# A graph transformer on one core: linears loaded a stage early, roots a step ahead, and PSUM operands in the edge stages

**Profile.** How to read it: one execution, slowest core, us unless ns; L and a number is a source line. 1 busy time by engine, 2 the same in 40 slices (tenths; PEclk the granted TensorE clock), 3 DMA queues, 4 the chain that set the end, 5 groups by cost and what they waited for, 6 DMA issues and landing times. The chain is left out here.

```text
span 3746.9 us, 63640 instructions
## 1 busy us (share of the span) xinstructions
PE 2153.5 (57%) x12612; PEld 1819.5 (49%) x12612; DVE 2030.4 (54%) x5057; ACT 1836.5 (49%) x6727; POOL 2034.8 (54%) x2064
## 2 busy tenths in 40 slices
PE   1567536565565655656466716655655656665556
PEld 1444325455555555555344415555555555555434
DVE  6576525555555555556355516555555555555376
ACT  0016515555555555556455505555555555555554
POOL 4205556665665665664255565665666656665066
PEclk7559957777777777777577757776677777677655
DMA  4418744444444444443455544444444444444411
GB/s 107 84 61 326 279 126 142 138 142 136 139 139 139 139 139 140 143 141 105 136 209 189 220 120 142 140 139 137 138 139 139 140 136 138 142 138 135 121 48 34
DMA packets 427378, 529.03 MB, mean 141 GB/s; under 512 B 71242, under 2 KB 342156, under 8 KB 414613
## 3 DMA queue, kind: packets, MB, share of 16 engines
q0 software_dynamic: 102144, 327.28, 27.8%
q1 hardware_dynamic: 293720, 183.50, 17.0%
q10 hardware_dynamic: 31248, 15.75, 1.6%
HBM read 393.41 MB, written 150.71 MB: 145 GB/s over the span
## 5 line engine op out<-in xcount | busy, mean ns | idle before, releaser
L1267 POOL DMA_INDIRECT g_rows<-node_kv,g_ids x1568 | 1565.0, 998 | 1009.4 <-issue 441.8
L1498 PE MATMUL g_ps_sum<-g_hot,g_rows 128*128 128x128 f32 x3136 | 610.2, 353 | 587.5 <-ACT acc L1437 372.4
L1498 PEld LDWEIGHTS g_ps_sum<-g_hot,g_rows 128*128 128x128 f32 x3136 | 541.7, 258 | 643.4 <-ACT acc L1437 396.0
L1437 ACT ACTIVATE acc<-acc,g_gained,g_scale x1568 | 607.2, 387 | 421.6 <-issue 405.5
L1517 PE MATMUL g_ps_q<-g_qw,g_hot_t 128*128 128x128 f32 x3136 | 642.0, 377 | 93.8 <-DMA g_qw<-node_q 41.3
L1517 PEld LDWEIGHTS g_ps_q<-g_qw,g_hot_t 128*128 128x128 f32 x3136 | 588.7, 283 | 107.7 <-DMA g_qw<-node_q 42.1
L1301 DVE TENSOR_TENSOR g_rows<-g_rows,g_ps_q 128x512 f32<-128x512 f32 x448 | 275.2, 614 | 585.3 <-remote 332.5
L1428 ACT ACTIVATE g_gained<-g_ps_sum,g_scale 128x1 f32<-128x1 f32 x1568 | 389.0, 248 | 326.0 <-issue 286.0
L1432 ACT ACTIVATE acc<-g_ps_sum 128x127 f32 x1568 | 420.1, 268 | 118.9 <-issue 112.8
L1506 PE MATMUL g_ps_hot<-ident,g_hot_t 128*128 128x128 f32 x1568 | 319.7, 332 | 107.9 <-issue 70.3
L1442 ACT ACTIVATE g_hot<-g_ps_hot 128x512 f32<-128x512 f32 x448 | 235.3, 526 | 205.1 <-remote 136.4
(11 more groups left out here) (249 smaller groups left out, 3271.3 us busy)
## 6 DMA issues: line engine op xcount, KB each, us to landing
g_qw<-node_q SPq DMA_DIRECT2D x1568, 64.0 KB
g_rank_row<-edge_rank SPq DMA_DIRECT2D x114, 448.0 KB
g_rows<-node_kv,g_ids POOLq DMA_INDIRECT x1568
node_h<-n_norm SPq DMA_DIRECT2D x112, 64.0 KB
n_h<-node_h ACTq DMA_DIRECT2D x14, 512.0 KB, 7.3
node_agg<-n_agg SPq DMA_DIRECT2D x24, 256.0 KB, 3.3
node_rows<-node_x SPq DMA_DIRECT2D x2, 1792.0 KB
node_q<-l_blank_q SPq DMA_DIRECT2D x1, 3200.0 KB
```

The source lines that it names most:

```text
L1267: g_.indirect_dma_start(out=rows[j][:, g, :], out_offset=None, in_=scratch["kv"][:, :], in_offset=bass.IndirectOffsetOnAxis(ap=ids[half][: ...
L1437: a.activation(at, at, ACT.Identity, scale=scale[j % 2][:, 0, g:g + 1], bias=gained[g % 2][:, :]).then_inc(s["joined"], 1)
L1498: ins = t.matmul(ps_sum[k % 2][:, g % FOUR, :], rows[j][:, g, D:2 * D], hot[j][:, g, :], start=True, stop=True)
```

**Old kernel.**

| | us |
|---|---|
| median of 3 runs (3736.59 to 3771.29) | 3755.02 |
| the profiled execution, time | 3748.68 |
| its span | 3746.9 |
| TensorE busy in the span | 2153.5 (57%) |
| GpSimd | 2034.8 (54%) |
| VectorE | 2030.4 (54%) |
| ScalarE | 1836.5 (49%) |

**Reference program.**

```python
def gt_layer(x, src, dst, ntype, etype, Wk, Wq, Wv, Wa, pri, Watt, Wmsg, skip, g, b):
    k = typed_linear(x, ntype, Wk).reshape(n, H, HS)      # y = x @ W[type]
    q = typed_linear(x, ntype, Wq).reshape(n, H, HS)
    v = typed_linear(x, ntype, Wv).reshape(n, H, HS)
    k_j, q_i, v_j = (k[src], q[dst], v[src])
    kw = rel_apply(k_j, etype, Watt)                      # per head and relation
    a = (kw * q_i).sum(-1) * pri[:, etype].T / SQRT_D
    ex = jnp.exp(a - jax.ops.segment_max(a, dst, num_segments=n)[dst])
    alpha = ex / (jax.ops.segment_sum(ex, dst, num_segments=n)[dst] + 1e-16)
    m = rel_apply(v_j, etype, Wmsg)
    agg = jax.ops.segment_sum(alpha[..., None] * m, dst, num_segments=n)
    out = jax.nn.silu(typed_linear(agg.reshape(n, HID), ntype, Wa))
    al = jax.nn.sigmoid(skip[ntype])[:, None]
    return layernorm(out * al + x * (1.0 - al)) * g + b

h = jnp.maximum(_layernorm(x), 0.0)
x = x + (gt_layer(gt_layer(h, ...), ...) @ Wff + bff)     # two layers
```

**Modification.**

`Wk`, `Wv`, `Wq` and `Wa` get buffers that live for the whole kernel; SyncE loads them during the edge stage in front (ScalarE, in the list stage, for the first). Skip, gain and shift are loaded in the list stage. In the node stages the loads of h (and, in the last, of the small vectors and x) are issued by SyncE, behind the stores of the sums but for the first h. The steps in front of the normalisation go one tile further ahead, and ScalarE takes the root one step before VectorE inverts it. In the edge stages the node numbers of the comparison, the forward scans and the reciprocal stand in PSUM, and TensorE turns the tiles' ends only after alpha.

```diff
+def load_linears(engine, c, weights, l):
+    if l < L:
+        for n, name in enumerate(("Wk", "Wv", "Wq")):
+            engine.dma_start(c["w_all"][:, :, n, :], weights[name][l].rearrange("t i o -> i t o")).then_inc(c["w_in"], 16)
+    if l > 0:
+        engine.dma_start(c["wa_all"][:, :, :], weights["Wa"][l - 1].rearrange("t i o -> i t o")).then_inc(c["w_in"], 16)
...
 # node_stage, sync
                         load(a_d[:, k * ABOUT:k * ABOUT + n, :], agg[k % 4][:, 0:n, :], a_out[k % 4])
+                        if k == 0:
+                            load(h[:, 0:TL, :], tiles(scratch["h"], 0), rows_in[0])
+                    for n in range(1, LOADS):
+                        load(h[:, n * TL:(n + 1) * TL, :], tiles(scratch["h"], n), rows_in[n])
+                if last:
+                    load(gain_in[:, :], weights["ln_g"][l - 2:l - 1, :].to_broadcast([P, D]), s["w_small"])
...
+                    load(xr[:, :, :], scratch["rows"].rearrange("(t p) d -> p t d", p=P), s["xr"])
...
 # node_stage, vector: gate, mix, statistics, moments and variances of i + 7 (were i + 6), linear_of of i + 9 (was i + 8)
 # node_stage, scalar: all dma_start gone
-                    if real(i + 2) and (i + 2) % 4 == 0:
-                        root((i + 2) // 4)
+                    if real(i + 3) and (i + 3) % 4 == 0:
+                        root((i + 3) // 4)
...
-                    if real(i + 7) and not first:
-                        silu(i + 7)
+                    if real(i + 8) and not first:
+                        silu(i + 8)
...
 # edge_stage
+        fwd, upto, number_ps = ps_a[0:GH, 2 * P:3 * P], ps_a[0:GH, 3 * P:4 * P], ps_a[:, 2 * P - 1:2 * P]
+        inverse = fwd
...
                 ranks(0, 0)
+                load_linears(sp, c, weights, l + 1)
                 over(sp, batch, None)
...
-                    v.tensor_scalar(hot_t[u][:, :, :].rearrange("p g e -> p (g e)"), rank_row[u][:, :], c["number"][:, 0:1], None,
+                    v.tensor_tensor(hot_t[u][:, :, :].rearrange("p g e -> p (g e)"), rank_row[u][:, :], number_ps.to_broadcast([P, G * P]),
                                     ALU.is_equal).then_inc(s["hot_t"], 1)
...
-                    v.reciprocal(upto[:, :], total[:, :]).then_inc(s["chain"], 1)
+                    v.reciprocal(inverse[:, :], total[:, :]).then_inc(s["chain"], 1)
...
                         pe.wait_ge(s["ends"], 2 * mid[0] + 2)
+                        pe.wait_ge(s["alpha"], mid[0] + 1)
                         t.matmul(ends_ps, c["head_of_row"][:, :], ends[:, :, :].rearrange("p a g -> p (a g)"), start=True, stop=True).then_inc(s["ends_ps"], 1)
-                        pe.wait_ge(s["alpha"], mid[0] + 1)
```

More of the change, by code:

```diff
@@ L75, in constants @@
     c["relations_in"] = sem("relations_in")
+    c["w_in"] = sem("weights_in")
+    c["w_all"], c["wa_all"] = sb("w_all", [P, TN, 3, D]), sb("wa_all", [P, TN, D])
+    c["skip"] = [sb(f"skip{l}", [P, TN]) for l in range(L)]
+    c["gain"], c["shift"] = ([sb(f"{n}{l}", [P, 1]) for l in range(L)] for n in ("gain", "shift"))
     c["ident"] = sb("ident", [P, P])
@@ L83, in constants @@
     c["type_iota"] = sb("type_iota", [P, TN])
-    c["type_iota_i"] = sb("type_iota_i", [P, P], I32)
     c["number_i"], c["number"] = sb("number_i", [P, 1], I32), sb("number", [P, 1])
     made, copied = sem("constants_made"), sem("constants_copied")
-    with nc.Block() as block:
+    with nc.sbuf_tensor("iota_i", [P, P], I32) as iota_i, nc.Block() as block:
         @block.gpsimd
@@ L91, in _ @@
             g.memset(c["ones"][:, :], 1.0).then_inc(made, 1)
-            g.iota(c["type_iota_i"][:, :], [[1, P]], base=0, channel_multiplier=0).then_inc(made, 1)
+            g.iota(iota_i[:, :], [[1, P]], base=0, channel_multiplier=0).then_inc(made, 1)
             g.iota(c["number_i"][:, :], [[0, 1]], base=0, channel_multiplier=1).then_inc(made, 1)
@@ L117, in _ @@
             nc.vector.tensor_copy(c["number"][:, :], c["number_i"][:, :]).then_inc(copied, 1)
-            nc.vector.tensor_copy(c["row"][:, :], c["type_iota_i"][:, :]).then_inc(copied, 1)
-            nc.vector.tensor_copy(c["type_iota"][:, :], c["type_iota_i"][:, 0:TN]).then_inc(copied, 1)
+            nc.vector.tensor_copy(c["row"][:, :], iota_i[:, :]).then_inc(copied, 1)
+            nc.vector.tensor_copy(c["type_iota"][:, :], iota_i[:, 0:TN]).then_inc(copied, 1)
             nc.vector.tensor_reduce(c["head_of_row"][:, :],
@@ L296, in _ @@
                                                 weights["pri"][l, hd:hd + 1, :].to_broadcast([HS, R])).then_inc(c["relations_in"], 16)
+                        nc.scalar.dma_start(c["skip"][l][:, :], weights["skip"][l:l + 1, :].to_broadcast([P, TN])).then_inc(c["relations_in"], 16)
+                        nc.scalar.dma_start(c["gain"][l][:, :], weights["ln_g"][l].rearrange("(d o) -> d o", o=1)).then_inc(c["relations_in"], 16)
+                        nc.scalar.dma_start(c["shift"][l][:, :], weights["ln_b"][l].rearrange("(d o) -> d o", o=1)).then_inc(c["relations_in"], 16)
+                load_linears(nc.scalar, c, weights, 0)
             @block.gpsimd
@@ L689, in node_stage @@
             h = sb("h", [P, TT, D])
-            skip, al, by_type = sb("skip", [P, TN]), sb("al", [P, TT]), sb("by_type", [P, TT, TN])
-            gain, shift = sb("gain", [P, 1]), sb("shift", [P, 1])
+            al, by_type, gates = sb("al", [P, TT]), sb("by_type", [P, TT, TN]), sb("gates", [P, TN])
+            skip, gain, shift = c["skip"][l - 1], c["gain"][l - 1], c["shift"][l - 1]
             agg = [sb(f"agg{u}", [P, ABOUT, D]) for u in range(4)]
@@ L695, in node_stage @@
             act_out = [sb(f"act_out{u}", [P, D]) for u in range(2)]
-            wa_all = sb("wa_all", [P, TN, D])
+            wa_all = c["wa_all"]
             wa = [sb(f"wa{u}", [P, D]) for u in range(3)]
         if not last:
-            w_all = sb("w_all", [P, TN, 3, D])
+            w_all = c["w_all"]
             w_of = [sb(f"w_of{u}", [P, 3, D]) for u in range(3)]
@@ L710, in over @@
         def over(step):
-            for i in range(-8, TT):
+            for i in range(-9, TT):
                 step(i)
@@ L736, in _ @@
                         load(a_d[:, k * ABOUT:k * ABOUT + n, :], agg[k % 4][:, 0:n, :], a_out[k % 4])
+                        if k == 0:
[4 more added lines that the diff above has]
+                    load(gain_in[:, :], weights["ln_g"][l - 2:l - 1, :].to_broadcast([P, D]), s["w_small"])
+                    load(shift_in[:, :], weights["ln_b"][l - 2:l - 1, :].to_broadcast([P, D]), s["w_small"])
+                    load(bff[:, :], weights["bff"].rearrange("(o d) -> o d", o=1).to_broadcast([P, D]), s["w_small"])
+                    load(wff[:, :], weights["Wff"], s["w_small"])
+                    load(xr[:, :, :], scratch["rows"].rearrange("(t p) d -> p t d", p=P), s["xr"])
                 def step(i):
@@ L763, in _ @@
                     v.tensor_tensor(by_type[:, :, :], tab["type"][:, :, :],
-                                    skip[:, :].rearrange("p (o t) -> p o t", o=1).to_broadcast([P, TT, TN]), ALU.mult).then_inc(s["by_type"], 1)
+                                    gates[:, :].rearrange("p (o t) -> p o t", o=1).to_broadcast([P, TT, TN]), ALU.mult).then_inc(s["by_type"], 1)
                     dve.wait_ge(s["by_type"], 1)
@@ L768, in _ @@
                 if last:
-                    dve.wait_ge(s["w_small"], 16 * 7)
+                    dve.wait_ge(s["w_small"], 16 * 4)
                 if not last:
-                    dve.wait_ge(c["relations_in"], 16 * 3 * H * L)
+                    dve.wait_ge(c["relations_in"], 16 * 3 * (H + 1) * L)
                     v.tensor_scalar(pri[:, :], pri[:, :], float(HS) ** -0.5, None, ALU.mult).then_inc(s["pri"], 1)
@@ L785, in weights_of @@
                     if i == 0:
-                        dve.wait_ge(s["w"], 16 * 3)
+                        dve.wait_ge(c["w_in"], 16 * (3 + 4 * l))
                     if i >= 3:
@@ L793, in linear_of @@
                     if i == 0:
-                        dve.wait_ge(s["wa"], 16)
+                        dve.wait_ge(c["w_in"], 16 * (3 + 4 * min(l, L - 1) + l // L))
                     if i >= 3:
@@ L883, in step @@
                         weights_of(i + 2)
[L884 to L889, removed]
+                    if real(i + 9) and not first:
+                        linear_of(i + 9)
+                    if last and real(i + 8):
+                        residual(i + 8)
+                    if real(i + 7) and not first:
+                        gate(i + 7)
                     if real(i) and not last:
@@ L893, in step @@
                         biased(i + 1)
-                    if real(i + 6) and not first:
-                        mix(i + 6)
+                    if real(i + 7) and not first:
+                        mix(i + 7)
                     if real(i) and not last:
                         rows_out(i, 3)
-                    if real(i + 6):
-                        statistics(i + 6)
```

(44 more changed lines are left out.)

**Effect.** Run time went up by 0.91%.

The changed kernel takes 3793.83 us against 3755.02 us (medians of 19 runs each): a ratio of 1.0091, 95% interval 1.0064 to 1.0117. It is slower by 0.9%, where 2% less was forecast. The ratios here are those of the fast runs alone, without single runs over 1.5% above the fastest of their kernel, and can differ by up to 0.0015 from the quotient of the two medians (here 1.0103). The profiled execution has a span of 3777.2 us.

What follows compares the result with a forecast made beforehand. The prediction gave the edge stages most weight, 112 batches of about 22.9 us, with GpSimd held beside VectorE's comparison. Gains of 13 + 10 + 20 + 45 = 88 us off 3755 led to 3675 us, range 3595 to 3750.

Steps and rivals of the forecast that it cites:

- up to 2.4 us a batch: Edge stages: GpSimd's idle time marked "remote", 52.1 us in the profiled groups, which it would get back at most.
- 0.4 us of it: Edge stages: the part of GpSimd's regained time counted as shortening each of 112 batches, 45 us in all.
- a discount on the gain: Edge stages: GpSimd also waits 50.0 us for the sums, so most of its regained time will not shorten the batch.
- my sum: Whole kernel: 13 + 10 + 20 + 45 = 88 us off 3755.
- The rival that I named: Edge stages: comparison 0.85 us longer in 112 batches all shows, 95 us against 43 won; slower by over 1%: 0.11.
- The 3807 us: Whole kernel: the time if the longer comparison costs 95 us against 43 us won in the node stages.
- 43 us: Node stages: the gain forecast there, from terms of 13, 10 and 20 us.
- the start of the second: Second node stage, opening 35.2 us without gathers: 20 to 24 us would stay, 13 us less.
- the last stage: Last node stage: 10 us less, with the small vectors now behind the h loads.
- the root a step ahead: Node stages, every fourth tile: hides perhaps half of VectorE's 2.19 us wait over 28 steps, 20 us.

**Why the prediction was wrong.**

**The main cause.** The kernel became slower by 0.9% because the edge stages' comparison takes its numbers from PSUM. With that one instruction put back, the changed kernel took 3656.76 us where the kernel before took 3691.81 (ratio 0.9895); with that one instruction added to the kernel before it took 3765.89 us (1.0208). It costs 2%; all else in the change gains about 1%. The loss lies in the edge stages, 2780.2 us together against 2702.6.

**Where the forecast failed.** It said that GpSimd, no longer held up by the comparison, would get back up to 2.4 us a batch, that most of this would not shorten the batch, but that 0.4 us of it would: 45 us won. The release was there: no gather took longer than 1126 ns (1846 before). It was smaller than I had it: GpSimd was busy 82 us less, 0.7 us in each of 112 batches; the 2.4 us were its idle time marked "remote", of which 136.3 of 244.5 us stayed. And the sign of its worth was wrong. GpSimd, done sooner, waited for the buffers that TensorE's sums free: that wait rose from 321.5 to 520.7 us, and the edge stages lost 78 us. The wait already stood in the profile of before, and I read it as a discount on the gain, where it could have been a reason to count no gain at all. That would have put the forecast 45 us higher; the loss itself, in no term of my sum, it would not have given.

**The rival that I named came near in time and is wrong as a cause.** I wrote that the slower side would come from the longer comparison, 0.85 us in every batch on the chain from the maxima to the shares (alpha), 95 us in all, 3807 us. The comparison did take 0.87 us longer, and alpha came 0.88 us later. But with a comparison of the same length in the same place, its numbers read from SBUF, the kernel took 3725.08 us against 3753.07 (0.9919); and with the long comparison from PSUM left in and one wait added to GpSimd's gathers, 3719.53 against 3750.84 (0.9927). Both are as fast as the changed kernel with the short comparison (0.9895 to 0.9926 in three versions), so the whole length can be hidden. VectorE works 108 us more over both edge stages, where it was idle for 1274 of 2702 us before. The 3807 us came near the measured 3793.83 by luck.

**What it is about the comparison.** Shown: neither its length, nor the read of PSUM, nor a late alpha makes the kernel slow by itself, as each of them stands in a fast kernel. An edit to GpSimd's program alone takes the loss away: a wait for alpha ahead of the sixth gather of each batch, which held GpSimd for 42.5 us in all, took the time from 1.0091 to 0.9927 of the kernel before and the wait for the sums from 520.7 to 316.0 us. From this I conclude that it counts when GpSimd's gathers run against the rest of the batch, and not how fast they run: a wait ahead of the third gather made it 1.0224, and the long comparison with its numbers from SBUF, moved behind alpha, made it 1.0071, though it slowed the gathers to 1026 ns on average. No run shows this timing directly. The granted TensorE clock does not sort the kernels: its mean was 0.705 in the slowest and 0.704 with the wait for alpha. GpSimd's wait for the sums does, but for the wait ahead of the third gather: 268 to 342 us in the kernel before and the five that were quicker than it, 431 to 521 in the four other slower ones. By which link an ill-timed gather lengthens the batch is open. One candidate stands in the section below.

**The hold itself.** The gather beside the short comparison took 1.78 us, the one beside the PSUM comparison 0.95. The Trainium skill ("SBUF — State Buffer", section "Who interferes with whom") states that VectorE in a two-port mode, which `tensor_scalar` can enter, and GpSimd shut each other out of a shared pair of ports for a whole instruction. The same section of the Trainium skill has it that an instruction of VectorE with at most one input from SBUF, outside these modes, does not contend with GpSimd. The two gathers agree with both statements. Taking the hold away made the kernel 2% slower, not faster.

**The node stages: about right in sum, not by terms.** I forecast 43 us, and 36 were won in the second and the last node stage of the profiled executions. For the start of the second I had 13 us, and 16.4 were won. For the last stage I had 10, with the small vectors behind h allowed for; its start gave 24.8, of which 8.6 were given back further on, where VectorE waits 15.0 us for these vectors: 16.2 us net. For the root a step ahead I had 20 us (half of the 2.19 us that I took it from, in 28 steps, is 31). VectorE's wait for the root fell from 53.8 us in all to 3.6, but in the second node stage only 19.9 - 16.4 = 3.5 us are left for all that comes behind the first gather, less than this stage varies between kernels in which it is the same; on another chip 4 to 13 us are left. So not all of this term came true; how much of it did is not shown. A wait that ends on one engine is worth what the next constraint leaves.

**What to carry to other kernels.**

An engine that waits for its consumer (here GpSimd for the sums that free its buffers) need not gain when its own work gets cheaper; ask what its earlier arrival will collide with, and count no gain for it without a reason. In a loop of several engines with few buffers, a delay may hold a favourable phase: before removing one, try the removal alone, and then a single wait on the producer at two or three places, since the best and the worst place differed here by 3% with the same work of the engines. When a rival's size fits the measured loss, still vary its length and its place separately.

**What the runs showed of the hardware.**

ScalarE's register, move and semaphore instructions take 17 to 46 ns by the median of most kinds, but some 0.7 us each in stretches of the edge stages (single ones up to 1.4 us). Those of over 0.4 us add up to 23% of the first edge stage, and to 24% before; some 10 and 12% are in ones that wait for no semaphore. They come mostly while packets of the gathers move: with the share of the DMA engines that these take averaged over 1 us, such instructions touch 43% of the quarter microseconds with a share of 0.3 to 0.5, and only 1% of those under 0.02 (before: 41% and 3%). ScalarE's timeline in such a stretch, in which the gaps marked "issue" hold such instructions:

```profile
1411.71 0.39 ACT L1444 ACTIVATE acc<-acc,g_gained,g_scale  x1
1412.23 0.60 ACT L1449 ACTIVATE g_hot<-g_ps_hot 128x512 f32<-128x512 f32 x1
1415.12 0.26 ACT L1435 ACTIVATE g_gained<-g_ps_sum,g_scale 128x1 f32<-128x1 f32 x1 [2.29 <-issue]
1415.84 0.28 ACT L1439 ACTIVATE acc<-g_ps_sum 128x127 f32 x1 [0.46 <-issue]
1418.00 0.39 ACT L1444 ACTIVATE acc<-acc,g_gained,g_scale  x1 [1.89 <-issue]
```

This would tie ScalarE's evictions, and through them the sums and GpSimd's buffers, to the moments at which gathers run, so it may be the missing link; no run here shows it. ScalarE's idle time marked "issue" ahead of its accumulations into `acc` was 518 us before and 603 after; it was 383 to 517 us in the five kernels quicker than the one before and 548 to 663 in four slower ones, but 426 in the slowest, with the wait ahead of the third gather. The total of the long instructions did not follow the ratios closely (23% of the first edge stage in the changed kernel and 23% with the comparison put back), and what makes them slow is not shown.

A comparison of two tensors in SBUF holds GpSimd's gathers too: the longest took 2842 ns, against 1126 with one operand in PSUM. The Trainium skill ("SBUF — State Buffer", section "Who interferes with whom") states that an instruction of VectorE with two inputs from SBUF contends with a GpSimd instruction that reads SBUF. The gathers, which take their row numbers (`g_ids`) from SBUF, agree with that. The same section of the Trainium skill infers that `tensor_tensor` leaves GpSimd's descriptor generation alone; the gather as a whole was held here, and no run shows which part of it.
